# Running sums of the softmax exponentials: from VectorE to GpSimd in three of four attention layers

## The chip, the cores and the metric

The kernel runs on one core of a Trainium2 chip. The metric is the device time of one execution in microseconds (us). The core's engines are TensorE (PE in the rows; PEld is its weight load), VectorE (DVE), ScalarE (ACT), GpSimd (POOL) and SyncE (SP). They run side by side and meet only at semaphores.

## The reference, cut to what matters

The program is a chain of eight layers over x of shape [2, 1024, 128] in float32: attention and feed-forward in turn, four of each, every one followed by a residual sum and a layer norm. What matters here is the attention:

```python
scores = einsum('bhqd,bhkd->bhqk', q, k) * scale      # masked in the first two
attn   = softmax(scores, axis=-1)
out    = einsum('bhqk,bhkd->bhqd', attn, v) @ Wo
```

The first attention layer has 8 heads of width 128 with rotary embedding and a norm of q and k, and a causal mask; the second has 16 heads of width 64 and a mask that is causal for the later half of the queries; the third has 16 heads of width 8; the fourth has 8 heads of width 64 without a mask, and its keys and values are shared by the heads.

## The kernel before, in words

A **unit** is one head of one batch entry. The first layer has 16 units (4 turns of a loop, 4 units each), the second 32 (8 turns of 4), the fourth 16 (4 turns of 4). Within a unit a loop over `k` runs through 8 tiles of 128 keys. For each, TensorE computes the scores of all queries into one of two PSUM banks (`score`, L559, or L933 and L935), ScalarE takes the exponential into one of four buffers of the ring `probs` (L664 in the first layer, L1047 in the second and fourth), and TensorE multiplies with the values (`product`). Beside that, the exponentials of the 8 tiles are added up into `prob_sum` (`add_up`: L728 and L731 in the first layer, L1111 and L1116 in the others). `prob_sum` is two buffers, for even and odd units. In the first layer the tile `k` is 1024 - 128k wide, since the mask leaves nothing before it; in the second tiles 0 to 3 are 1024 wide and tiles 4 to 7 are 512, 384, 256 and 128; in the fourth all are 1024.

When a unit is through, the next one finishes it in its first steps. TensorE sums `prob_sum` over the partitions with a matmul by ones (`sums.add`, L445, waits for the last add of the unit), ScalarE copies the rows, TensorE transposes them (`sums.turn`, L457), VectorE takes the reciprocal (`sums.invert`, L465), TensorE projects the output in three groups of query tiles (`out_group`, L582 and L970) and VectorE adds each group into the residual `res` (`norm_group`, L741 and L1127). Group 0 waits for `invert`; groups 1 and 2 wait for the `norm_group` of the group in front.

VectorE also prepares units to come. In the first layer this is the rotary embedding and the norm: `sum_squares` (L690), `by_cos` (L695), `upper_by_sin` (L702) and `roots` (the eleven short steps L247 to L254, each waiting for the one in front) for the unit after the next, then `lower_by_sin` (L706), `rotate` (L711) and `norm_q` (L717) for the next. In the second and fourth it splits the queries into two parts that together hold the float32 value: `split` (a CAST, L778, and a subtraction, L782).

Nothing but the order in which the code is written and the semaphores set the order on an engine: each engine runs its queue in order. For VectorE's step `k` of a unit in the first layer:

```python
if k == 1 and not (first and u == 0):
    sums.invert(dve, *earlier, rec_sum[:, 0:TB])
add_up(turn, u, k)
if k < len(late) and not (last and u == UNITS - 1):
    late[k](*following)
if k in OUT_STEPS and not (first and u == 0):
    norm_group(*earlier, OUT_STEPS.index(k))
if k >= TURN_STEP and not (last and u >= 2):
    early[k - TURN_STEP](*later)
```

GpSimd has no work in the program.

Of the kernel before, what the change touches and what calls it, by code (L numbers as in the profile page):

```python
# [28 lines left out]
P = 128  # L29
# [66 lines left out]
def program(nc, d, out, only=None):  # L96
# [3 lines left out]
    with ctx:  # L100
# [67 lines left out]
        def add(**functions):  # L168

            stages.append(functions)  # L170
# [23 lines left out]
        def start():  # L194
# [21 lines left out]

            add(sync=sync, vector=vector, tensor=tensor, scalar=scalar)
            turn(x_tok, x_ch, loaded=True)
# [248 lines left out]
        def attention_0():  # L467
# [39 lines left out]
            def side_free(pe, t, u):  # L507
                pe.wait_ge(added.sem, added.here(t, (u + 1) * TB))

                wait(pe, t_copied, t, (u + 2) * 4 if not isinstance(t, int) else min((u + 2) * 4, UNITS * 4 * (TURNS - t)))  # L510
# [174 lines left out]
            def vector(dve):  # L685
# [36 lines left out]

                def add_up(turn, u, k):

                    dve.wait_ge(exp_done.sem, exp_done.here(turn, u * TB + k + 1))
                    src, acc = probs[:, k % RING, k * P:T], prob_sum[:, u % 2, k * P:T]
                    if k == 0:
                        nc.vector.tensor_copy(acc, src).then_inc(added.sem, 1)  # L728
                    else:
                        dve.wait_ge(added.sem, added.here(turn, u * TB + k))  # L730
                        nc.vector.tensor_tensor(acc, acc, src, ALU.add).then_inc(added.sem, 1)  # L731

                def norm_group(t, u, g):
# [11 lines left out]
                def body(turn, first=False, last=False):  # L745
                    for u in range(UNITS):
                        later, following, earlier = unit_at(turn, u, 2), unit_at(turn, u, 1), unit_at(turn, u, -1)
                        for k in range(TB):
                            if k == 1 and not (first and u == 0):
                                sums.invert(dve, *earlier, rec_sum[:, 0:TB])  # L750
                            add_up(turn, u, k)
                            if k < len(late) and not (last and u == UNITS - 1):
                                late[k](*following)
                            if k in OUT_STEPS and not (first and u == 0):
# [16 lines left out]

            add(sync=sync, tensor=tensor, scalar=scalar, vector=vector)
            post_norm()
# [10 lines left out]
        def attention_64_direct(name, heads, masked, shared, src, places, start_res):  # L784
# [278 lines left out]
            def vector(dve):  # L1063
# [42 lines left out]

                def add_up(turn, u, k):

                    dve.wait_ge(exp_done.sem, exp_done.here(turn, u * TB + k + 1))
                    if k == 1:  # L1110
                        nc.vector.tensor_tensor(prob_sum[:, u % 2, :], probs[:, 0, :], probs[:, 1, :], ALU.add  # L1111
                                                ).then_inc(summed.sem, 2)
                    elif k:
                        dve.wait_ge(summed.sem, summed.here(turn, u * TB + k))
                        part = prob_sum[:, u % 2, low_of(k):T]
                        nc.vector.tensor_tensor(part, part, probs[:, k % RING, low_of(k):T], ALU.add  # L1116
                                                ).then_inc(summed.sem, 1)

                def norm_group(t, u, g):
# [12 lines left out]
                def body(turn, first=False, last=False):  # L1132
                    for u in range(UNITS):
                        later, earlier = unit_at(turn, u, 2), unit_at(turn, u, -1)
                        project = not (last and u >= 2)
                        for j in range(PHASE):
# [32 lines left out]

            add(sync=sync, tensor=tensor, scalar=scalar, vector=vector)  # L1170

# [1293 lines left out]
        block = ctx.enter_context(nc.Block())  # L2465

        @block.sync
        def _(sp):
# [123 lines left out]
```

## Time and profile before

| | before |
|---|---|
| median of 3 runs, us | 2691.52 (2691.43 to 2695.23) |
| span of the profiled execution, us | 2688.6 |
| TensorE busy in the span | 2393.1 us, 89% |
| VectorE busy | 1545.5 us, 57% |
| ScalarE busy | 1416.8 us, 53% |
| GpSimd busy | 0.2 us |

The span runs from the first to the last instruction; the time of a run holds the launch around it too, some 2.9 us here. Busy shares are means over eight layers with different limits.

### The profile page before, as it was taken

The numbers are of one execution on the slowest core, as the hardware profiler recorded it, in microseconds if no ns is written. First come the engines' busy times: TensorE is split into PE (matmuls) and PEld (weight loads), VectorE is DVE, ScalarE is ACT, GpSimd is POOL, SyncE is SP. The second block draws the span as 40 slices with busy tenths as digits, with TensorE's granted clock in tenths as the row PEclk, the third lists the DMA queues.
The fourth block names the chain that finished last, engine by engine and source line by source line (L and its number), as shares of the span: only waits on it lengthen the run. The fifth ranks groups of instructions, "written<-read, shape, count | busy, mean of one in ns | idle before, by whom it ended". The sixth has DMA issues, their size and how long they took to land.

```text
span 2688.6 us, 38860 instructions
## 1 busy us (share of the span) xinstructions
PE 2393.1 (89%) x13263; PEld 1527.5 (57%) x13263; DVE 1545.5 (57%) x3468; ACT 1416.8 (53%) x2079; POOL 0.2 (0%) x4
## 2 busy tenths in 40 slices
PE   6999999799789999999737999789957999948997
PEld 3555555699656666666411222279944555527886
DVE  4677776422457767677685222142255666668887
ACT  3555554244245555555326999634424555535774
POOL 0000000000000000000000000000000000000000
PEclk9999999799889999999967999989977999968998
DMA  1000000000100000000000000000000000000000
GB/s 67 1 1 1 0 0 1 18 23 24 36 8 5 1 3 4 4 4 0 1 8 1 1 1 0 1 25 24 18 4 14 3 3 0 1 26 9 16 24 16
DMA packets 10963, 26.49 MB, mean 10 GB/s; under 512 B 1480, under 2 KB 4832, under 8 KB 10464
## 3 DMA queue, kind: packets, MB, share of 16 engines
q1 hardware_dynamic: 10848, 25.05, 3.0%
q8 instruction: 61, 1.00, 0.2%
q14 instruction: 54, 0.44, 0.1%
HBM read 24.00 MB, written 1.05 MB: 9 GB/s over the span
## 4 chain that ended last, share of the span: by engine, by line
PE 82%; DVE 10%; ACT 3%; issue 3%; DMA 1%; SPq 0%; DVEq 0%; ACTq 0%
PE ot L1627 13%; PE ot L957 11%; PE s L933 6%; PE s L935 5%; PE s L559 5%; PE ot L570 5%; PE mm L970 4%; PE mm L527 4%; PE ot L2105 4%; PE s L2130 4%; PE s L1617 3%; PE s L1618 3%; PE s L1619 3%; PE mm L921 2%; PE mm L923 1%
## 5 line engine op out<-in xcount | busy, mean ns | idle before, releaser
L1047 ACT ACTIVATE probs<-s,zeros 128x1024 f32<-128x1024 f32 (+4 forms) x384 | 347.2, 920 | 311.2 <-PE s L935 186.6
L1650 ACT ACTIVATE big_a<-s,big_c 128x512 f32<-128x512 f32 x384 | 261.1, 697 | 225.7 <-PE s L1619 225.1
L1627 PEld LDWEIGHTS ot<-big_c,big_a 128*128 128x128 f32 x3072 | 356.1, 192 | 12.0 <-issue 5.6
L1627 PE MATMUL ot<-big_c,big_a 128*128 128x128 f32 x3072 | 357.8, 275 | 3.6 <-DVE big_a L1675 3.6
L1116 DVE TENSOR_TENSOR big_c<-big_c,probs 128x1024 f32<-128x1024 f32 (+4 forms) x288 | 258.2, 897 | 85.7 <-ACT probs L1047 77.9
L957 PE MATMUL ot<-probs,big_c 128*64 128x512 f32 (+2 forms) x1280 | 302.9, 575 | 0.0
L2183 ACT ACTIVATE probs<-s,zeros 128x1024 f32<-128x1024 f32 x256 | 267.2, 1113 | 60.6 <-PE s L2130 59.0
L1774 DVE SCALAR_TENSOR_TENSOR res<-ot,small,res 128x128 f32<-128x128 f32 x384 | 108.1, 344 | 329.1 <-PE ot L1627 328.9
L933 PE MATMUL s<-a1d_q_rows,a1d_k_high 128*128 128x512 f32 (+3 forms) x384 | 155.1, 404 | 0.0
L232 PE MATMUL mm<-const,x_tok 128*128 128x128 f32 x144 | 36.5, 425 | 132.6 <-DVE x_tok L278 122.7
L559 PE MATMUL s<-q_ch,k_ch 128*128 128x512 f32 (+3 forms) x384 | 153.7, 500 | 0.0
L664 ACT ACTIVATE probs<-s,zeros,half 128x1024 f32<-128x1024 f32 (+7 forms) x128 | 106.7, 834 | 87.3 <-PE s L559 78.3
L2130 PE MATMUL s<-q_ch,k_ch 64*128 64x512 bf16 x512 | 143.4, 391 | 8.6 <-ACT probs L2183 6.8
L570 PE MATMUL ot<-probs 128*128 128x512 f32 (+3 forms) x384 | 148.5, 496 | 0.1
L970 PEld LDWEIGHTS mm<-out_w,o_ch 128*128 128x128 f32 x768 | 99.4, 191 | 85.4 <-issue 64.4
L957 PEld LDWEIGHTS ot<-probs,big_c 128*64 128x64 f32 x1280 | 74.8, 135 | 122.5 <-issue 102.5
L935 PE MATMUL s<-a1d_q_rows,a1d_k_low 128*128 128x512 f32 (+3 forms) x384 | 142.0, 370 | 0.0
L2105 PE MATMUL ot<-probs,wide_w 128*32 128x512 f32 x1024 | 139.2, 617 | 1.3 <-ACT probs L2183 0.4
L1127 DVE SCALAR_TENSOR_TENSOR res<-mm,rec_all,res 128x128 f32<-128x128 f32 x384 | 112.3, 345 | 46.5 <-PE mm L970 44.8
L1649 ACT ACTIVATE big_b<-s,big_c 128x512 f32<-128x512 f32 x128 | 90.8, 710 | 74.5 <-PE s L1619 55.9
L1028 ACT ACTIVATE big_c<-mm,big_b 128x512 f32<-128x512 f32 x128 | 88.1, 689 | 79.0 <-PE mm L923 78.7
L527 PE MATMUL mm<-wide_w,x_ch 128*128 128x384 f32 (+1 forms) x256 | 118.2, 546 | 11.1 <-ACT probs L634 9.5
(248 smaller groups left out, 3919.7 us busy)
## 6 DMA issues: line engine op xcount, KB each, us to landing
big_c<-in_f_w SPq DMA_DIRECT2D x24, 514.0 KB, 3.6
big_b<-in_a_dup SPq DMA_DIRECT2D x8, 258.0 KB, 2.6
wide_w<-in_a_wqkv SPq DMA_DIRECT2D x1, 1536.0 KB, 7.9
nrm_ch<-in_a_rope SPq DMA_DIRECT2D x1, 1024.0 KB, 9.9
out_w<-in_a_wo_twice SPq DMA_DIRECT2D x1, 1024.0 KB, 8.1
out<-x_tok SPq DMA_DIRECT2D x1, 1024.0 KB, 5.1
out_w<-in_f3g_w SPq DMA_DIRECT2D x1, 514.0 KB, 5.3
out_w<-in_a_wo SPq DMA_DIRECT2D x1, 512.0 KB, 10.7
```

The source lines that it names most:

```text
L559: ins = nc.tensor.matmul(dst[:, a:z], k_ch[:, b, k * P:(k + 1) * P], q_ch[:, b, a:z], start=True, stop=not own)
L570: ins = nc.tensor.matmul(ot[:, a:z], v[u][:, k, :], probs[:, k % RING, a:z], start=(k == 0), stop=(k == TB - 1 or z <= CH and k == TB // 2 ...
L933: nc.tensor.matmul(dst[:, a:z], k_over[u][:, keys], q_rows[:, u, a:z], start=True, stop=False)
L935: ins = nc.tensor.matmul(dst[:, a:z], k_under[u][:, keys], q_rows[:, u, a:z], start=False, stop=not own)
L957: ins = nc.tensor.matmul(ot[odd * DK:(odd + 1) * DK, a:z], v[:, b, k, h, :], probs[:, k % RING, a:z], start=(j == 0), stop=(k == last_key( ...
L1047: nc.scalar.activation(probs[:, k % RING, low:T], s[x][:, low:T], ACT.Exp, bias=zeros[:], scale=scale).then_inc(exp_done.sem, 1)
L1116: nc.vector.tensor_tensor(part, part, probs[:, k % RING, low_of(k):T], ALU.add).then_inc(summed.sem, 1)
L1627: ins = nc.tensor.matmul(ot[:, ((n - 1) % 2) * CH + t * D:((n - 1) % 2) * CH + (t + 1) * D], hidden[:, (n - 1) % 2, f, t * P:(t + 1) * P], ...
L1650: nc.scalar.activation(hidden[:, n % 2, f, :], banks[f], ACT.Relu, bias=bias).then_inc(h_copied.sem, 1)
L2105: ins = nc.tensor.matmul(ot[DV * h:DV * (h + 1), c * CH:(c + 1) * CH], v_one[:, b, k, h, :], probs[:, (k % 2) * G2 + h, c * CH:(c + 1) * C ...
L2130: ins = nc.tensor.matmul(s[i % 2][:, c * CH:(c + 1) * CH], k_rows[rows_of(h), b, h // 2, k * P:(k + 1) * P], q_rows[rows_of(h), b, h // 2, ...
L2183: nc.scalar.activation(probs[:, (k % 2) * G2 + h, :], s[i % 2][:], ACT.Exp, bias=zeros[:], scale=D2 ** -0.5).then_inc(exp_done.sem, 1)
```

## The change

The three `add_up` loops leave VectorE's queue and become the only work of GpSimd's. An add waits there for its exponential, and for the add in front of it; the first add of a unit also waits until TensorE has read the `prob_sum` buffer two units ago (`sums.rows_ready`). In the first layer the copy of tile 0 becomes a multiplication by a broadcast column of ones. TensorE's `sums.add` in the first layer gets a wait for `out_done`, which the order on VectorE gave before.

```diff
@@ first layer
             def side_free(pe, t, u):
                 pe.wait_ge(added.sem, added.here(t, (u + 1) * TB))
+                wait(pe, out_done, t, u * len(GROUPS))
...
                             if k == 1 and not (first and u == 0):
                                 sums.invert(dve, *earlier, rec_sum[:, 0:TB])
-                            add_up(turn, u, k)
...
+            def pool(gp):
+                def add_up(turn, u, k):
+
+                    gp.wait_ge(exp_done.sem, exp_done.here(turn, u * TB + k + 1))
+                    src, acc = probs[:, k % RING, k * P:T], prob_sum[:, u % 2, k * P:T]
+                    if k == 0:
+                        wait(gp, sums.rows_ready, turn, u - 1)
+                        nc.gpsimd.tensor_tensor(acc, src, ones_f[:].broadcast_to((P, T)), ALU.mult
+                                                ).then_inc(added.sem, 1)
+                    else:
+                        gp.wait_ge(added.sem, added.here(turn, u * TB + k))
+                        nc.gpsimd.tensor_tensor(acc, acc, src, ALU.add).then_inc(added.sem, 1)
...
@@ second and fourth layer
                                 if project and (j, x) in slots[:len(pieces[later[1]])]:
                                     add_bias(*later, slots.index((j, x)))
-                                add_up(turn, u, 2 * j + x)
...
+            def pool(gp):
+                def add_up(turn, u, k):
+
+                    gp.wait_ge(exp_done.sem, exp_done.here(turn, u * TB + k + 1))
+                    if k == 1:
+                        wait(gp, sums.rows_ready, turn, u - 1)
+                        nc.gpsimd.tensor_tensor(prob_sum[:, u % 2, :], probs[:, 0, :], probs[:, 1, :], ALU.add
+                                                ).then_inc(summed.sem, 2)
+                    elif k:
+                        gp.wait_ge(summed.sem, summed.here(turn, u * TB + k))
+                        part = prob_sum[:, u % 2, low_of(k):T]
+                        nc.gpsimd.tensor_tensor(part, part, probs[:, k % RING, low_of(k):T], ALU.add
+                                                ).then_inc(summed.sem, 1)
...
```

GpSimd's queue in the first layer, one unit of the first turn, with what each instruction waits for (`nrm` holds `prob_sum`):

```order
L772 TENSOR_TENSOR nrm<-probs,ones_f 128x1024 [waits a0_exp_done]
L776 TENSOR_TENSOR nrm<-nrm,probs 128x896 [waits a0_added,a0_exp_done]
L776 TENSOR_TENSOR nrm<-nrm,probs 128x768 [waits a0_added,a0_exp_done]
L776 TENSOR_TENSOR nrm<-nrm,probs 128x640 [waits a0_added,a0_exp_done]
L776 TENSOR_TENSOR nrm<-nrm,probs 128x512 [waits a0_added,a0_exp_done]
L776 TENSOR_TENSOR nrm<-nrm,probs 128x384 [waits a0_added,a0_exp_done]
L776 TENSOR_TENSOR nrm<-nrm,probs 128x256 [waits a0_added,a0_exp_done]
L776 TENSOR_TENSOR nrm<-nrm,probs 128x128 [waits a0_added,a0_exp_done]
```

All eight adds of a unit stand here now, one behind the other, with nothing else between them.

VectorE's queue in the first layer from the last step of `roots` to the second group, before (`big_a` and `big_b` hold the rotated q and k and the terms by sin, `stats` the reciprocals):

```order
L254 SCALAR_TENSOR_TENSOR rstd<-half,rstd 128x16
L728 COPY nrm<-probs 128x1024
L706 TENSOR_TENSOR big_b<-big_c,nrm_ch 128x16x64
L465 RECIPROCAL stats<-mm 128x2x4
L731 TENSOR_TENSOR nrm<-nrm,probs 128x896
L711 TENSOR_TENSOR big_a<-big_a,big_b 128x2048
L741 SCALAR_TENSOR_TENSOR res<-mm,stats,res 128x128 x3
L731 TENSOR_TENSOR nrm<-nrm,probs 128x768
```

The same place with the change (its lines are some rows lower in the file, L710 is L706 and so on):

```order
L257 SCALAR_TENSOR_TENSOR rstd<-half,rstd 128x16
L710 TENSOR_TENSOR big_b<-big_c,nrm_ch 128x16x64
L468 RECIPROCAL stats<-mm 128x2x4
L715 TENSOR_TENSOR big_a<-big_a,big_b 128x2048
L735 SCALAR_TENSOR_TENSOR res<-mm,stats,res 128x128 x3
```

The adds are gone from between; `lower_by_sin` (L710) stands right behind `roots`, and still ahead of the reciprocal.

VectorE's queue in the fourth layer, from the reciprocal of a unit to its second group, before (`big_c` holds `prob_sum` and the raw queries):

```order
L465 RECIPROCAL rec_all<-mm 128x2x4
L1116 TENSOR_TENSOR big_c<-big_c,probs 128x1024 x2
L778 CAST a3d_q_rows<-big_c 128x1024
L782 TENSOR_TENSOR a3d_q_rows<-big_c,a3d_q_rows 64x1024
L1127 SCALAR_TENSOR_TENSOR res<-mm,rec_all,res 128x128 x3
L1116 TENSOR_TENSOR big_c<-big_c,probs 128x1024 x2
L1127 SCALAR_TENSOR_TENSOR res<-mm,rec_all,res 128x128 x3
```

The same place with the change, where the three groups of the unit are one run of eight instructions:

```order
L468 RECIPROCAL rec_all<-mm 128x2x4
L791 CAST a3d_q_rows<-big_c 128x1024
L795 TENSOR_TENSOR a3d_q_rows<-big_c,a3d_q_rows 64x1024
L1128 SCALAR_TENSOR_TENSOR res<-mm,rec_all,res 128x128 x8
```

The two instructions of `split` stand right behind the reciprocal now, and still ahead of group 0.

## Rows read from the trace of the kernel before

**Rows 1.** The page's first part: busy us, share of the span, instructions

```profile
PE 2393.1 (89%) x13263; PEld 1527.5 (57%) x13263; DVE 1545.5 (57%) x3468; ACT 1416.8 (53%) x2079; POOL 0.2 (0%) x4
```

**Rows 2.** Windows of the three layers: length, busy by engine, granted clock, DMA

```profile
45.00:470.00 425.00, 416.77 (x1770) 243.24 (x1768) 303.83 (x535) 238.84 (x467) 0.00 (x0) 1.00 0.00 1
742.00:1345.00 603.00, 578.55 (x3135) 353.69 (x3135) 408.50 (x740) 317.68 (x447) 0.00 (x0) 0.97 0.01 3
2032.00:2395.00 363.00, 329.44 (x1577) 183.52 (x1575) 231.39 (x395) 182.37 (x212) 0.00 (x0) 0.94 0.01 2
```

**Rows 3.** Waits of TensorE in these windows: us in total, times, longest

```profile
PE mm L547 <- ACT probs L634: 4.3, 15, 0.7
...
PE mm L445 <- DVE nrm L731: 1.3, 1, 1.3
...
PE mm L970 <- DVE res L1127: 1.9, 2, 1.0
...
PE mm L921 <- DVE a3d_w_lo L782: 2.1, 1, 2.1
```

**Rows 4.** VectorE's lines in the first and fourth layer: busy us, mean ns

```profile
L731 DVE TENSOR_TENSOR nrm<-nrm,probs 128x896 f32<-128x896 f32 (+6 forms) x111 | 76.6, 690 | 65.8 <-ACT probs L664 65.8
L711 DVE TENSOR_TENSOR big_a<-big_a,big_b 128x2048 f32<-128x2048 f32 x16 | 36.5, 2284 | 0.0
...
L1116 DVE TENSOR_TENSOR big_c<-big_c,probs 128x1024 f32<-128x1024 f32 x96 | 117.5, 1224 | 40.2 <-ACT probs L1047 36.4
```

**Rows 5.** ScalarE, first layer, tiles 0 and 1: start, us

```profile
216.88 1.20 ACT L664 ACTIVATE probs<-s,zeros,half 128x1024 f32<-128x1024 f32 x1 [1.21 <-PE s L559]
...
220.12 1.10 ACT L664 ACTIVATE probs<-s,zeros,half 128x896 f32<-128x896 f32 x1 [0.42 <-PE s L559]
```

**Rows 6.** VectorE, first layer, the same unit: start, us

```profile
213.38 2.29 DVE L695 TENSOR_TENSOR big_a<-big_c,nrm_ch 128x2048 f32<-128x2048 f32 x1
...
217.26 0.17 DVE L247 TENSOR_SCALAR var_eps<-var_eps 128x16 f32<-128x16 f32 x1
...
219.35 0.17 DVE L254 SCALAR_TENSOR_TENSOR rstd<-half,rstd 128x16 f32<-128x16 f32 x1
...
220.25 1.22 DVE L706 TENSOR_TENSOR big_b<-big_c,nrm_ch 128x1024 f32<-128x1024 f32 x1
221.59 0.21 DVE L465 RECIPROCAL stats<-mm 128x8 f32<-128x8 f32 x1
```

**Rows 7.** TensorE, first layer, the same unit: transposed sums, group 0

```profile
219.92 0.38 PE L457 MATMUL mm<-const,sum_rows 128*128 128x128 f32 x2
...
223.15 0.83 PE L582 MATMUL mm<-out_w,o_ch 128*128 x6
```

**Rows 8.** ScalarE, fourth layer, tiles 1 to 3 of a unit: start, us

```profile
2208.15 1.11 ACT L1047 ACTIVATE probs<-s,zeros 128x1024 f32<-128x1024 f32 x1
...
2211.78 1.13 ACT L1047 ACTIVATE probs<-s,zeros 128x1024 f32<-128x1024 f32 x1
2212.80 0.59 ACT L1025 COPY big_c<-mm 128x512 f32<-128x512 f32 x1
2213.56 1.11 ACT L1047 ACTIVATE probs<-s,zeros 128x1024 f32<-128x1024 f32 x1 [0.17 <-PE s L935]
```

**Rows 9.** VectorE, fourth layer, the same unit: start, us

```profile
2215.85 0.69 DVE L778 CAST a3d_q_rows<-big_c 128x1024 fp32r<-128x1024 f32 x1
2216.57 1.22 DVE L782 TENSOR_TENSOR a3d_q_rows<-big_c,a3d_q_rows 64x1024 fp32r<-64x1024 f32 x1
2217.83 0.87 DVE L1127 SCALAR_TENSOR_TENSOR res<-mm,rec_all,res 128x128 f32<-128x128 f32 x3
```

**Rows 10.** TensorE, fourth layer: group 1 between two sums over partitions

```profile
2209.83 0.64 PE L445 MATMUL mm<-big_c,ones_w 128*32 128x256 f32 x8
...
2219.82 0.94 PE L970 MATMUL mm<-out_w,o_ch 128*128 x6
...
2229.45 0.64 PE L445 MATMUL mm<-big_c,ones_w 128*32 128x256 f32 x8
```

More of the change, by code:

```diff
@@ L215, in scalar @@
                 act.wait_ge(ones_ready, 1)
-            add(sync=sync, vector=vector, tensor=tensor, scalar=scalar)
+            def pool(gp):
+                gp.wait_ge(ones_ready, 1)
+            add(sync=sync, vector=vector, tensor=tensor, scalar=scalar, pool=pool)
             turn(x_tok, x_ch, loaded=True)
@@ L721, in vector @@
                 late = (lower_by_sin, rotate, norm_q)
[L723 to L731, printed above, removed]
                 def norm_group(t, u, g):
@@ L770, in vector, with body @@
                 dve.wait_ge(out_done.sem, TURNS * UNITS * len(GROUPS))
-            add(sync=sync, tensor=tensor, scalar=scalar, vector=vector)
+            def pool(gp):
[9 more added lines that the diff above has]
+                        nc.gpsimd.tensor_tensor(acc, acc, src, ALU.add).then_inc(added.sem, 1)
+                def body(turn, first=False, last=False):
+                    for u in range(UNITS):
+                        for k in range(TB):
+                            add_up(turn, u, k)
+                each_turn(gp, body, TURNS)
+            add(sync=sync, tensor=tensor, scalar=scalar, vector=vector, pool=pool)
             post_norm()
@@ L1105, in add_bias @@
                         .broadcast_to((P, tiles, 2, DK)), ALU.add).then_inc(v_copied.sem, 1)
[L1107 to L1117, printed above, removed]
                 def norm_group(t, u, g):
@@ L1168, in vector, with pool, body @@
                 dve.wait_ge(out_done.sem, out_done.here(PAIRS, 0))
-            add(sync=sync, tensor=tensor, scalar=scalar, vector=vector)
+            def pool(gp):
+                def add_up(turn, u, k):
[9 more added lines that the diff above has]
+                                                ).then_inc(summed.sem, 1)
+                def body(turn, first=False, last=False):
+                    for u in range(UNITS):
+                        for k in range(1, TB):
+                            add_up(turn, u, k)
+                each_turn(gp, body, PAIRS)
+            add(sync=sync, tensor=tensor, scalar=scalar, vector=vector, pool=pool)
         def attention_64(name, heads, masked, shared, src, start_res):
@@ L2465, in program, with _ @@
         block = ctx.enter_context(nc.Block())
+        @block.gpsimd
+        def _(gp):
+            for stage in stages:
+                if "pool" in stage:
+                    stage["pool"](gp)
         @block.sync
```

## Prediction

> **What bounds the kernel now.** The page's first part is read first: TensorE is busy for 89% of the span, VectorE for 57%, and GpSimd does nothing but 0.2 us of setting up [rows 1]. Such shares mix eight layers, so the next view is the windows of the three layers that the change touches. There TensorE is busy for 416.8 of 425, 578.6 of 603 and 329.4 of 363 us, at the full granted clock or near it, and what is missing lies mostly at the layers' ends [rows 2]. VectorE has 304, 409 and 231 us of work in them: a lighter VectorE is worth only what TensorE waits for it. The waits say how much that is. In the first layer TensorE's most frequent wait is for ScalarE; the one for the sums is a single 1.3 us, and in the other two the waits for VectorE are one or two each, of 2 us in total per line [rows 3]. So the adds, though VectorE spends some 77 us on them in the first layer alone [rows 4], are hidden behind TensorE. The question is not what their removal saves but whether they stay hidden on another engine, and whether that engine disturbs VectorE.
>
> **What is removed.** 464 VectorE instructions in 64 units: 8 in each unit of the first layer (the seven additions 690 ns in the mean), 7 in the others (1224 ns each in the fourth) [rows 4]; all of it beside TensorE's work. It gives back at most the waits that end with it. I take the 1.3 us of the first layer and call the rest, which stands behind projections, groups and weights, nothing: **-1 us**.
>
> **What an add costs on GpSimd.** No row shows GpSimd on data. The lower bound is VectorE's own 1.22 us for 1024 columns [rows 4]. A row in between is VectorE's pass over 2048 columns, 2.28 us [rows 4]: so long would an engine take that fetched its two operands one after the other. If it also wrote only after that, three passes of 1.14 us make 3.42 us, the upper bound. I take 2.28 us, since an add has two operands to fetch whatever else it does, and by width 2.0 us for 896 columns. The Trainium skill (GPSIMD Engine Reference, Performance versus the Vector engine) gives 4497 ns for an fp32 add of 2048 columns, from which 2.25 us for 1024 would be an estimate; no run here shows it yet.
>
> **Whether the adds stay hidden.** In the first layer a unit's eight adds are 4.5 times a full one, 10.3 us, and a unit is about 26.6 us (425 us for 16) [rows 2]. In the second they are 3 + 1.25 full ones, 9.7 us, of some 18.8. The fourth is the tightest: 7 x 2.28 = 16.0 us in a unit of 19.6 us, by two sums over partitions, 2209.83 and 2229.45 [rows 10]. There the chain goes: tile 1 is out at 2209.26, tile 2 at 2212.91, tile 3 at 2214.67 [rows 8]; the adds run to 2211.6, 2215.2, 2217.5, and in pairs of tiles on to about 2227.0, against the 2229.45 at which TensorE asks. Hidden, with 2 us to spare. At the layer's end nothing covers it: tiles 6 and 7 come about 1 us apart, so two adds of 2.28 behind one another in place of 1.22 end some **2 us** later, once. In the first two layers the last adds are 128 wide and cost nothing.
>
> **Whether VectorE is disturbed.** This is the disputed cost. A CAST of 1024 columns, one operand, takes VectorE 0.69 us, a subtraction with two operands 1.22 [rows 9]: it fetches two elements at a time, so it has two ways into SBUF, and two operands need both. GpSimd must get its operands in some way too. At the one end it has a way of its own, and VectorE's wait is 0. At the other it takes one of VectorE's: then an add and a VectorE instruction with two SBUF operands (or a CAST) shut each other out, and the later one waits for the whole of the earlier. The trace can't tell, with GpSimd idle. The Trainium skill (SBUF — State Buffer, Who interferes with whom) says that the second is so: a pair of ports is shared and held for a whole instruction, when VectorE has two SBUF inputs or copies at double rate; no run here shows it yet. I take the second end, because two ways that VectorE already fills leave a third to be assumed, and walk it through.
>
> First layer, one unit. VectorE begins `roots` at 217.26, and its eleven steps, 0.21 us apart, ended at 219.52 [rows 6]. (It loses the adds of tiles 5 to 7 before this and waits for GpSimd's in `by_cos` and `upper_by_sin`; the two about cancel.) Tile 0 is out at 218.08 [rows 5]; five steps are done by then, and each following step has to wait for its own predecessor, a gap in which GpSimd gets in: add 0 from 218.3 to 220.55. Four more steps; tile 1 is out at 221.22 [rows 5], add 1 from 221.35 to 223.35. The last two steps end at 223.8, `lower_by_sin` at 225.0, the reciprocal at 225.3, where it ended at 221.8 [rows 6]. The sums to invert were there from 220.3 on. TensorE's group 0, begun at 223.15 [rows 7], waits for the reciprocal: **2.1 us**. Everything behind it in TensorE's queue, the scores of tile 2 first, moves by as much, and so does the next unit: no later slack gives it back. `roots` stands ahead of 14 units that have a reciprocal (not the first, not the last): 14 x 2.1 = **29 us**.
>
> Fourth layer. The queries to split are there at 2213.39 [rows 8]. Add 2 holds until 2215.2; CAST to 2215.9; add 3 gets in, to 2218.2; the subtraction to 2219.4; group 0 of `norm_group` (0.87) to 2220.3. TensorE's group 1 stood at 2219.82 [rows 10]: **0.5 us** of wait, in 13 units (no split in the last two, no group in the first), **6.5 us**. The adds behind it end at 2228.6, still in time. In the second layer the same pair stands ahead of the same group; half of the units have two value pieces on TensorE ahead of group 1, and the adds from tile 4 on are short. I take **0**, and for the range the fourth layer's half us in 16 units, 8 us.
>
> The new wait for `out_done` is over before it is asked: group 2 ends in step 3, the sum is in the next unit's step 0. Ring buffers are no trouble either: the exponential of a tile needs the add four tiles back.
>
> Sum: -1 + 2 + 29 + 6.5 = 36.5 us on the span of 2688.6, 2725.1; with the 2.9 us by which the median stands above the span, **2728 us**.
>
> **The rivals.**
>
> *No disturbance.* GpSimd has its own way, or an instruction that follows 0.03 us behind another keeps GpSimd out, so that `roots` and the split pass in one piece. Then TensorE's queue runs as before: -1 + 2, 2693 us, within 0.2% (5 us, about what a measurement of this kernel tells from no change). For it speaks that nothing in the trace forbids it, and that the whole loss above hangs on GpSimd getting in between steps 0.21 us apart. Chance 0.30.
>
> *Only wide instructions are shut out.* The 16-column steps of `roots` pass beside an add. `lower_by_sin` then waits from 219.5 to 220.5, the reciprocal ends near 222.0, before 223.15: the first layer costs nothing, the fourth its 6.5, 2699 us. 0.09.
>
> *GpSimd is the bound.* At 3.42 us the fourth layer needs 23.9 us of adds in 19.6: 4.3 x 15 = 65 us, 2757 without any disturbance; with it 14 x 4.2 + 15 x 6.2, 2845. It decides from 2.8 us (19.6 / 7) on, at 2.5 if the split takes its 1.9 us out of the same time. 0.08.
>
> *Faster.* VectorE's lighter queue brings its reciprocals, splits and groups forward, and all the waits for it in these layers fall, 1.3 + 1.9 + 2.1 in the rows and a few smaller: 2685 us. Against it: those at the layers' ends are chains of group upon group, with no add in them. 0.05.
>
> **How the numbers follow.** Forecast 0.48, with its own range of 2712 (GpSimd at 1.9 us, 14 x 1.4, nothing in the fourth) to 2755 (at 2.7, 14 x 2.9 + 13 x 1.35, and the second layer's share). The range that leaves out only the slow GpSimd and the faster case has to reach down to no disturbance and up over the forecast's: 2690 to 2765. Faster 0.05, same 0.30, slower 0.65.
>
> **What would show it.** In the trace after: GpSimd's full adds near 2.3 us from start to start where they queue; the steps of `roots` in two or three bunches with gaps as long as an add, and TensorE's L586 (group 0) waiting for the reciprocal L468 some 2 us in most units of the first layer; in the fourth, L983 waiting for `norm_group`. No such waits and `roots` in one piece: no disturbance, and the forecast is wrong. L448 waiting for the adds in the fourth layer's middle: GpSimd is the bound. The forecast also fails if an add takes below some 1.75 us, for then `roots` is through before add 1 begins.

## The result, and the profile after

The changed kernel takes 2711.31 us (median of 4 runs, 2710.2 to 2713.04) against 2691.47 us for the kernel before on the same chip: ratio 1.0076, 95% interval 1.0062 to 1.0090, 19.8 us slower. The span of the profiled execution grew by 21.8 us, from 2688.6 to 2710.4. (A run takes 1.8 us more than its own span, as 2712.21 against 2710.4 here; the 2.9 us named for the kernel before hold the difference between two runs as well.)

In the file of the changed kernel L445 is L448, L457 is L460, L465 is L468, L559 is L563, L582 is L586, L664 is L668, L706 and L711 are L710 and L715, L778 and L782 are L791 and L795, L970 is L983, L1047 is L1060, L1127 is L1128. The page's first part, which answers to [rows 1]:

```profile
PE 2398.2 (88%) x13263; PEld 1531.5 (57%) x13263; DVE 1418.4 (52%) x3004; ACT 1415.7 (52%) x2079; POOL 879.7 (32%) x468
```

464 instructions went from VectorE to GpSimd. VectorE lost only 127 us of busy time by it, 1545.5 to 1418.4, though the 111 additions of the first layer and the 96 of the fourth alone were 194 us [rows 4]: what stayed on VectorE got longer. The windows of the three layers (length, busy time of PE, PEld, DVE, ACT and POOL, granted clock, DMA), for [rows 2]:

```profile
45.00:470.00 425.00, 410.66 (x1727) 238.92 (x1727) 288.11 (x403) 234.93 (x462) 218.91 (x122) 1.00 0.00 1
742.00:1345.00 603.00, 582.94 (x3139) 356.26 (x3137) 361.59 (x476) 318.86 (x450) 375.00 (x224) 0.97 0.02 7
2032.00:2395.00 363.00, 336.62 (x1594) 187.04 (x1594) 153.72 (x202) 181.93 (x209) 278.77 (x112) 0.95 0.01 4
```

These windows stand at fixed times and the work in them has moved, so they say only how much GpSimd is busy: most in the fourth layer, 279 of 363 us. What TensorE waits for in the first and in the fourth layer (us in total, times, longest), for [rows 3]:

```profile
PE mm L586 <- DVE stats L468: 6.8, 4, 2.8
...
PE mm L448 <- POOL nrm L776: 1.1, 1, 1.1
...
PE mm L983 <- DVE res L1128: 5.2, 15, 1.0
PE mm L448 <- POOL big_c L1181: 4.6, 2, 3.0
...
PE mm L934 <- DVE a3d_w_lo L795: 3.6, 4, 2.1
```

New are three waits of group 0 for the reciprocal (L586 for L468; the fourth, 0.4 us at the layer's end, was there before), thirteen short ones of the groups in the fourth layer (15 instead of 2), three for the split of the next turn's weights (`a3d_w_lo`, 4 instead of 1), and two for GpSimd's adds, of 3.0 us at the fourth layer's first sum and 1.6 at its last. The wait for the sums at the end of the first layer did not go away: 1.1 us for GpSimd now, where it was 1.3 for VectorE. GpSimd's own lines (busy us, mean ns), in the fourth and the second layer together and in the first:

```profile
L1181 POOL TENSOR_TENSOR big_c<-big_c,probs 128x1024 f32<-128x1024 f32 x160 | 401.4, 2509 | 39.7 <-ACT probs L1060 20.7
...
L776 POOL TENSOR_TENSOR nrm<-nrm,probs 128x896 f32<-128x896 f32 x16 | 43.0, 2688 | 18.2 <-ACT probs L668 18.1
L772 POOL TENSOR_TENSOR nrm<-probs,ones_f 128x1024 f32<-128x1024 f32 x16 | 32.2, 2011 | 77.2 <-ACT probs L668 74.7 <-PE mm L448 2.4
```

An add of 1024 columns takes 2.5 us in the mean. One of 896 columns takes 2.7, more than the wider one, so something holds it; the multiplication of tile 0 (L772) takes only 2.0. VectorE's lines show the other side, in the first layer (four lines) and in the fourth (two):

```profile
L715 DVE TENSOR_TENSOR big_a<-big_a,big_b 128x2048 f32<-128x2048 f32 x16 | 54.1, 3383 | 0.1
L735 DVE SCALAR_TENSOR_TENSOR res<-mm,stats,res 128x128 f32<-128x128 f32 x128 | 37.4, 343 | 58.8 <-PE mm L586 56.9 <-DVE big_a L715 1.7
L694 DVE TENSOR_REDUCE var_eps<-big_b 128x16 f32<-128x2048 f32 x15 | 34.3, 2286 | 66.5 <-ACT big_b L643 66.5
...
L256 DVE TENSOR_TENSOR half<-half,var_eps 128x16 f32<-128x16 f32 x45 | 24.1, 535 | 2.0 <-DVE half L255 0.5
...
L795 DVE TENSOR_TENSOR a3d_q_rows<-big_c,a3d_q_rows 64x1024 fp32r<-64x1024 f32 x16 | 48.6, 3039 | 0.5
...
L791 DVE CAST a3d_q_rows<-big_c 128x1024 fp32r<-128x1024 f32 x16 | 35.3, 2206 | 27.1 <-ACT big_c L1038 27.1
```

`rotate` went from 2284 ns [rows 4] to 3383, the 16-column steps of `roots` (L256) from 0.17 us to 535 ns in the mean, the CAST from 0.69 to 2.21 and the subtraction from 1.22 to 3.04 [rows 9]. A held instruction shows in the trace as a longer one, not as idle time. The reduction over columns (L694, 2286 ns) and the group's addition with one operand from PSUM (L735, 343 ns) are not longer than before.

**Two units of the first layer.** VectorE, first in a unit whose reciprocal is late, then in the next one, where it is not (start and duration in us):

```profile
192.04 0.42 DVE L250 TENSOR_SCALAR var_eps<-var_eps 128x16 f32<-128x16 f32 x1
...
193.33 1.91 DVE L255 SCALAR_TENSOR_TENSOR half<-rstd 128x16 f32<-128x16 f32 x1
...
196.14 0.17 DVE L256 TENSOR_TENSOR half<-half,var_eps 128x16 f32<-128x16 f32 x1 [0.28 <-DVE half L255]
...
196.56 3.04 DVE L710 TENSOR_TENSOR big_b<-big_c,nrm_ch 128x1024 f32<-128x1024 f32 x1
199.72 0.21 DVE L468 RECIPROCAL stats<-mm 128x8 f32<-128x8 f32 x1
...
220.68 0.42 DVE L250 TENSOR_SCALAR var_eps<-var_eps 128x16 f32<-128x16 f32 x1
...
222.18 1.87 DVE L256 TENSOR_TENSOR half<-half,var_eps 128x16 f32<-128x16 f32 x1
...
224.93 1.23 DVE L710 TENSOR_TENSOR big_b<-big_c,nrm_ch 128x1024 f32<-128x1024 f32 x1
226.28 0.21 DVE L468 RECIPROCAL stats<-mm 128x8 f32<-128x8 f32 x1
```

GpSimd in the same two units, add 0 and add 1 of each:

```profile
193.31 1.89 POOL L772 TENSOR_TENSOR nrm<-probs,ones_f 128x1024 f32<-128x1024 f32 x1 [0.89 <-ACT probs L668]
196.45 2.07 POOL L776 TENSOR_TENSOR nrm<-nrm,probs 128x896 f32<-128x896 f32 x1 [1.25 <-ACT probs L668]
...
222.13 1.89 POOL L772 TENSOR_TENSOR nrm<-probs,ones_f 128x1024 f32<-128x1024 f32 x1 [1.06 <-ACT probs L668]
225.19 2.90 POOL L776 TENSOR_TENSOR nrm<-nrm,probs 128x896 f32<-128x896 f32 x1 [1.17 <-ACT probs L668]
```

In both units add 0 begins just ahead of a step of `roots`, which then takes 1.9 us instead of 0.17: it waits for the whole of add 0. What follows is a close race. In the first unit add 1 begins at 196.45, and `lower_by_sin` (L710) comes 0.11 us behind it and takes 3.04 us, 1.82 more than alone; the reciprocal is late. In the second `lower_by_sin` begins at 224.93, 0.26 us ahead of add 1, and takes 1.23; now add 1 is the one that is held (2.90 instead of 2.07), and TensorE does not wait for that. TensorE's group 0 (L586) in the two units:

```profile
200.19 0.93 PE L586 MATMUL mm<-out_w,o_ch 128*128 x6 [1.72 <-DVE stats L468]
...
227.04 0.83 PE L586 MATMUL mm<-out_w,o_ch 128*128 x6
```

It waits 1.72 us in the one and not at all in the other. The start of add 1 less that of `lower_by_sin`, in us, in the fourteen units with a reciprocal to wait for (negative: add 1 is first):

```
0.35  0.35  0.35  0.29  -0.11  0.26  0.26  -0.25  0.12  0.26  0.26  0.18  0.35  -0.18
```

Three of the fourteen are lost, all by 0.25 us or less. To see where the 21.8 us arise I took the start of TensorE's sum over partitions (L448, L445 before) in each of the 64 units of both traces, and the difference, after less before. It is 1.9 us in units 0 to 4 of the first layer, 3.9 from unit 5, 6.05 from unit 8, and 10.0 from unit 14: three steps of 2.0, 2.2 and 4.1, at the units with a late reciprocal. The third step is a wait of 2.8 us and something more, which the windows around it show:

```profile
440.00:445.00 5.00, 2.18 (x9) 0.99 (x8) 4.79 (x8) 0.79 (x1) 2.08 (x1) 1.00 0.00 0
445.00:450.00 5.00, 5.00 (x15) 2.59 (x15) 3.50 (x6) 0.99 (x1) 1.36 (x1) 0.66 0.00 0
```

TensorE is busy for 2.18 of 5 us, and in the next 5 us its granted clock is 0.66 in the mean: 1.2 GHz for about 3.4 us of them, which loses 1.7 us.

The 1.9 us that are there from the first unit on are not the change's. They arise from 55.9 to 60.5 us, before GpSimd's first add at 62.1, where the same matmuls take nearly twice as long (the first scores 1.91 us against 1.02); two of the kernels below, with GpSimd's adds in all three layers, don't have them, and two with VectorE's adds in the first layer do. What brings them is open.

**A unit of the fourth layer**, VectorE from `split` to group 1, for [rows 9]:

```profile
2230.18 2.48 DVE L791 CAST a3d_q_rows<-big_c 128x1024 fp32r<-128x1024 f32 x1 [1.24 <-ACT big_c L1038]
2232.69 3.30 DVE L795 TENSOR_TENSOR a3d_q_rows<-big_c,a3d_q_rows 64x1024 fp32r<-64x1024 f32 x1
2236.03 0.87 DVE L1128 SCALAR_TENSOR_TENSOR res<-mm,rec_all,res 128x128 f32<-128x128 f32 x3
```

And TensorE, for [rows 10]:

```profile
2226.59 0.64 PE L448 MATMUL mm<-big_c,ones_w 128*32 128x256 f32 x8
...
2236.95 0.94 PE L983 MATMUL mm<-out_w,o_ch 128*128 x6 [0.30 <-DVE res L1128]
...
2246.57 0.64 PE L448 MATMUL mm<-big_c,ones_w 128*32 128x256 f32 x8
```

The CAST is held for 1.8 us, the subtraction for 2.1, group 0 ends at 2236.90, and group 1 waits 0.30 us for it. The unit is 19.98 us long where it was 19.62.

**The first unit of the fourth layer** is a case of its own. GpSimd's seven adds follow one another there almost without a pause (six of them are merged into the second row), and TensorE's sum waits for the last of them:

```profile
2066.95 2.38 POOL L1176 TENSOR_TENSOR big_c<-probs 128x1024 f32<-128x1024 f32 x1 [730.69 <-issue]
2069.47 16.00 POOL L1181 TENSOR_TENSOR big_c<-big_c,probs 128x1024 f32<-128x1024 f32 x6
...
2085.53 0.64 PE L448 MATMUL mm<-big_c,ones_w 128*32 128x256 f32 x8 [3.04 <-POOL big_c L1181]
```

From TensorE's last wait ahead of it to this sum are 24.65 us, at a mean granted clock of 0.94. In the two kernels below that have the fourth layer's adds on VectorE the same stretch takes 21.59 and 21.75, at 0.93, so the wait costs its 3.0 us. (The trace of the kernel before has 23.1 there, at 0.87.)

The whole account of the span, by the same differences: 1.9 before the first add, 8.2 in the first layer's units, 1.1 from there to the second, 1.2 in the second, 0.7 to the fourth layer's first sum, 8.0 from there to its last (6.4 from unit to unit and 1.7 at the last sum), 0.7 behind it: 21.8. The 0.7 hold the wait of 3.0 and a gain that is not the change's: in the same two kernels the way from the second layer's last sum to the fourth's first is 1.2 and 1.8 us shorter than before. What is the change's by these views is 8.2 + 1.2 + 3.0 + 8.0 = 20.4 us, beside 19.8 of the medians.

### The profile page after: what moved, and what is told of

Its sections match the earlier page's. It is cut to its first block, busy times and chain, and to the rows that moved or that the text cites. A ratio compares the mean times of both kernels' runs of the same rounds, so it can differ in the third digit from the quotient of the medians.

```text
span 2710.4 us, 38896 instructions
## 1 busy us (share of the span) xinstructions
PE 2398.2 (88%) x13263; PEld 1531.5 (57%) x13263; DVE 1418.4 (52%) x3004; ACT 1415.7 (52%) x2079; POOL 879.7 (32%) x468
## 4 chain that ended last, share of the span: by engine, by line
PE 54%; issue 31%; DVE 9%; ACT 4%; POOL 1%; DMA 1%; DVEq 0%; ACTq 0%; SPq 0%; POOLq 0%
PE ot L1648 8%; PE ot L970 7%; PE s L563 4%; PE ot L574 4%; PE s L946 4%; PE mm L531 4%; PE s L948 3%; PE mm L983 3%; PE s L1638 2%; PE s L1639 2%; PE s L1640 2%; PE mm L934 1%; PE mm L929 1%; DVE a3d_q_rows L791 1%; PE mm L448 1%
## 5 line engine op out<-in xcount | busy, mean ns | idle before, releaser
L1181 POOL TENSOR_TENSOR big_c<-big_c,probs 128x1024 f32<-128x1024 f32 (+4 forms) x288 | 539.0, 1872 | 86.2 <-ACT probs L1060 55.1
L1060 ACT ACTIVATE probs<-s,zeros 128x1024 f32<-128x1024 f32 (+4 forms) x384 | 346.9, 919 | 316.6 <-PE s L948 172.6
L1176 POOL TENSOR_TENSOR big_c<-probs 128x1024 f32<-128x1024 f32 x48 | 114.9, 2393 | 1161.9 <-issue 750.4
L970 PE MATMUL ot<-probs,big_c 128*64 128x512 f32 (+2 forms) x1280 | 303.0, 576 | 0.0
L776 POOL TENSOR_TENSOR nrm<-nrm,probs 128x896 f32<-128x896 f32 (+6 forms) x112 | 193.5, 1728 | 177.3 <-ACT probs L668 172.8
L1128 DVE SCALAR_TENSOR_TENSOR res<-mm,rec_all,res 128x128 f32<-128x128 f32 x384 | 112.4, 345 | 142.1 <-PE mm L983 140.7
L668 ACT ACTIVATE probs<-s,zeros,half 128x1024 f32<-128x1024 f32 (+7 forms) x128 | 106.5, 832 | 97.0 <-PE s L563 87.9
L563 PE MATMUL s<-q_ch,k_ch 128*128 128x512 f32 (+3 forms) x384 | 155.9, 506 | 0.0
L983 PEld LDWEIGHTS mm<-out_w,o_ch 128*128 128x128 f32 x768 | 101.5, 195 | 91.0 <-DVE res L1128 46.8
L970 PEld LDWEIGHTS ot<-probs,big_c 128*64 128x64 f32 x1280 | 74.8, 135 | 122.6 <-issue 103.6
L983 PE MATMUL mm<-out_w,o_ch 128*128 (+1 forms) x768 | 122.6, 294 | 8.4 <-DVE res L1128 7.1
```

The lines of the kernel that those rows point to most:

```text
L563: ins = nc.tensor.matmul(dst[:, a:z], k_ch[:, b, k * P:(k + 1) * P], q_ch[:, b, a:z], start=True, stop=not own)
L776: nc.gpsimd.tensor_tensor(acc, acc, src, ALU.add).then_inc(added.sem, 1)
L970: ins = nc.tensor.matmul(ot[odd * DK:(odd + 1) * DK, a:z], v[:, b, k, h, :], probs[:, k % RING, a:z], start=(j == 0), stop=(k == last_key( ...
L983: ins = nc.tensor.matmul(out_bank[:, i * D:(i + 1) * D], o_ch[:, u % 2, tile * P:(tile + 1) * P], wo[:, bass.ds((t * 2 + u % 2) * D, D)], ...
L1060: nc.scalar.activation(probs[:, k % RING, low:T], s[x][:, low:T], ACT.Exp, bias=zeros[:], scale=scale).then_inc(exp_done.sem, 1)
L1181: nc.gpsimd.tensor_tensor(part, part, probs[:, k % RING, low_of(k):T], ALU.add).then_inc(summed.sem, 1)
```

## The experiments

The growth of that difference inside each layer (last sum less first sum, us) for all kernels; the 3.0 us at the fourth layer's first sum lie ahead of it and are in no column:

```
kernel     first   second   fourth     what it is
after        8.2      1.2      8.0     the change
c_first      8.2      0.0      0.0     only the first layer's adds moved
c_second     0.0      1.1      0.0     only the second's
c_fourth     0.0      0.0      8.2     only the fourth's
e_invert     2.1      1.1      9.0     reciprocal ahead of lower_by_sin
e_split      6.5      0.0      4.2     split behind group 0
e_both       2.1      0.0      5.4     both
e_full0      6.5      1.1      8.2     add 0 as tile 0 + tile 0
e_long0     33.3      1.2      8.1     add 0 as tile 0 + a table
```

**One layer at a time.** Three kernels with the adds of one layer on GpSimd and the others back in VectorE's queue; the second and fourth layer share a function, so there each `add_up` loop asks which layer it is:

```diff
+            ON_POOL = shared          # c_second: not shared
...
+                                if not ON_POOL:
+                                    add_up(turn, u, 2 * j + x)
```

> Only the first layer's adds on GpSimd; the second and fourth as before. By the theory (a late reciprocal in a few units, where add 1 gets ahead of lower_by_sin) 6 to 10 us over the kernel before, 2698 to 2701, with TensorE's group 0 waiting for the reciprocal 6 to 7 us in 3 or 4 units. By the rival that the loss is GpSimd's slowness where the adds are tight, in the fourth layer, nothing: within 2 us of before. By the forecast's own size 29 us.

> Only the second layer's adds on GpSimd. By the theory 1 to 2 us over the kernel before (TensorE's sums are 0.05 to 0.15 us further apart in half of the units); by the rival that every layer with adds on GpSimd loses in proportion to GpSimd's busy time (375 of 873 us here), about 9 us.

> Only the fourth layer's adds on GpSimd. By the theory 9 to 11 us over the kernel before: 0.3 us in an ordinary unit and 1.0 in the first of a turn (groups late behind the split), and some 2 us at the end, where two adds of 2.4 us follow one another. By the rival that GpSimd's adds are themselves the bound there, TensorE's sum over the partitions waits for them in most units.

Measured, against 2690.3 us for the kernel before on that chip: 2695.76 for the first layer (ratio 1.0017, 1.0008 to 1.0026), 2689.74 for the second (1.0000, 0.9991 to 1.0009), 2701.88 for the fourth (1.0048, 1.0034 to 1.0062). That is 5.5, -0.6 and 11.6 us, 16.5 together beside the 19.8 of the whole. The steps of each layer are the same as in the whole (table), so the three don't act on each other, and the fourth layer, not the first, is the dearest: to its 8.2 us come 3.1 at its first sum. The 5.5 us of the first layer lie a little below the 6 to 10 that were expected, and below the 8.2 of the trace, which is that of the slowest of the eleven runs (2699.09) and has the spell at 1.2 GHz at unit 14. In it TensorE's group 0 waits for the reciprocal four times, 6.8 us, as with the whole change.

**The two engines by themselves.** The changed kernel with a measuring stage ahead of everything: GpSimd's and VectorE's instructions first alone, then side by side, each waiting for the one in front on its engine.

```diff
+            two = lambda dve: done(dve, 3, lambda: nc.vector.tensor_tensor(f, e, g, ALU.add))
...
+            reduce = lambda dve: done(dve, 4, lambda: nc.vector.tensor_reduce(within[:, 0:1], e, AX.X, ALU.add))
+            small = lambda dve: done(dve, 12, lambda: nc.vector.tensor_tensor(f[:, 0:16], e[:, 0:16], g[:, 0:16], ALU.add))
...
+            phases = [(adds(), None), ..., (None, two), ..., (adds(), two), (adds(), copy), (adds(), reduce), (adds(), small), ...]
```

> Ahead of the changed kernel stands a stage that times both engines by themselves, with 1024 columns of fp32 unless said otherwise: GpSimd adds alone (also 512 and 128 columns), the multiplication by a broadcast column alone, VectorE's addition, copy, sum over the columns and 16-column instructions alone, and then pairs of the two engines at once. By the theory of exclusion (an add and a VectorE instruction with two SBUF operands, or a copy, shut each other out): alone about 2.4 us an add, 1.9 the multiplication, 1.22 an addition, 0.69 a copy; together the two alternate, so that VectorE's additions and copies show 2.4 us more each and GpSimd's adds wait for them in turn, three of each taking about 3 x (2.4 + 1.2) = 11 us; the sums over columns (one operand) and the 16-column instructions with one operand are as fast as alone; of twelve 16-column additions about three show 2.4 us and nine show 0.17. By the rival of a shared bandwidth every instruction is stretched by a like factor, with no instruction that waits for a whole add, and the one-operand ones stretch too. By the rival of no contention nothing changes.

GpSimd's lines alone: an addition of 1024 columns with two full operands, and the multiplication by a broadcast column (mean ns behind the comma):

```profile
L233 POOL TENSOR_TENSOR big_a<-big_a 128x1024 f32<-128x1024 f32 x3 | 7.0, 2342 | 14.8 <-DVE big_b L261 14.6
...
L238 POOL TENSOR_TENSOR big_a<-big_a,ones_f 128x1024 f32<-128x1024 f32 x3 | 5.7, 1893 | 0.2
```

An addition of 512 columns takes 1264 ns and one of 128 columns 456. VectorE alone takes 1226 ns for an addition of 1024 columns, 1220 for a sum over them, 694 for a copy, 175 for an addition of 16. Side by side, with its additions (first pair), its sums over 1024 columns (third line), its 16-column additions (last line):

```profile
L233 POOL TENSOR_TENSOR big_a<-big_a 128x1024 f32<-128x1024 f32 x3 | 9.7, 3229 | 17.1 <-DVE within L248 16.9
L244 DVE TENSOR_TENSOR big_b<-big_a,big_b 128x1024 f32<-128x1024 f32 x3 | 7.7, 2571 | 0.1
...
L246 DVE TENSOR_REDUCE within<-big_a 128x1 f32<-128x1024 f32 x4 | 4.9, 1220 | 0.1
...
L247 DVE TENSOR_TENSOR big_b<-big_a,big_b 128x16 f32<-128x16 f32 x12 | 8.3, 693 | 2.8 <-POOL big_a L233 2.4
```

The additions alternate: one of GpSimd takes 3.2 us there, which is its own 2.34 and most of one of VectorE's. The copies are held in the same way (2245 ns in the mean instead of 694). The 16-column additions, far from slipping past, are 693 ns in the mean, and the longest is 2346, a whole add. Only the sums over columns, with one operand, keep their time (those over 16 columns too, 170 ns), and GpSimd keeps its own beside them (2343). The multiplication by a broadcast column holds VectorE's additions as well (2848 ns in the mean). So the exclusion that the prediction took for its forecast is shown, and the rivals without it, or with it for wide instructions alone, are out. The Trainium skill (SBUF — State Buffer, Who interferes with whom) says that whichever of the two issues first has the shared ports for the whole instruction, when VectorE reads two inputs from SBUF or copies, and that a reduction never contends on trn2; the trace agrees, with 2346 against 175 ns for the one and 1220 in both cases for the other. The estimate of 2.25 us from the Trainium skill (GPSIMD Engine Reference, Performance versus the Vector engine) stands against 2.34 measured for an addition, and 1.89 for the form with a broadcast operand.

**The order on VectorE.** If the losses come through what stands ahead of the waited-for instruction on VectorE, they must go when that instruction is put ahead, with every add left on GpSimd. In the first layer the reciprocal passes `lower_by_sin` (the `late` steps come one step of `k` later):

```diff
-                            if k < len(late) and not (last and u == UNITS - 1):
-                                late[k](*following)
+                            if 0 < k <= len(late) and not (last and u == UNITS - 1):
+                                late[k - 1](*following)
```

> The changed kernel, with VectorE's reciprocal of a unit moved ahead of lower_by_sin in the first layer (lower_by_sin, rotate and norm_q each one step later). By the theory TensorE's group 0 no longer waits for the reciprocal in units 5, 8 and 14, and the first layer is within 1 us of the kernel before, apart from 1.8 us at its very start that GpSimd has no part in: 8 us less than the changed kernel, 1.0045 of the one before. By the rival that the first layer loses to GpSimd's lateness or to a slower TensorE, the 8 us stay.

In the second and fourth layer `split` goes behind group 0:

```diff
-                            if j == 1 and project:
-                                split(*later, "q")
                             if j and not (first and u == 0):
                                 norm_group(*earlier, j - 1)
+                            if j == 1 and project:
+                                split(*later, "q")
```

> The changed kernel, with the split of the queries in the second and fourth layer moved behind norm_group of group 0. By the theory TensorE's group 1 waits no more: 0.3 us in 13 units of the fourth layer and 0.1 in half of the second's, 5 us less than the changed kernel, 1.0055 of the one before. The 0.7 us at three turns of the fourth layer (the weights' split) and the 1.7 us at its end stay. By the rival that GpSimd's adds are the bound there, nothing changes, or the sum over the partitions waits instead.

And both:

> Both of these orders together. By the theory the two losses add up and so do the cures: 13 us less than the changed kernel, 1.0025 of the one before, or 6 to 7 us over it; what is left is the end of the fourth layer, its weights' split and the layers' start. None of the theories has it faster than the kernel before by more than 1 us, since TensorE does not wait for VectorE there.

Measured: 2703.64 us for the first (ratio to before 1.0056, 1.0042 to 1.0069), 2705.15 for the second (1.0061, 1.0048 to 1.0075), 2699.79 for both (1.0041, 1.0028 to 1.0055), with 2689.66 for before on that chip. With the reciprocal ahead, the first layer's difference is flat from unit 0 to unit 13 and grows by 2.1 at unit 14, where other waits come in its place, TensorE's in the first layer:

```profile
PE mm L586 <- DVE res L735: 3.2, 3, 1.3
...
PE mm L551 <- DVE big_a L721: 0.9, 1, 0.9
```

With `split` behind group 0 the second layer's 1.2 us are gone and the fourth's 8.0 are 4.2. TensorE's waits there:

```profile
PE mm L448 <- POOL big_c L1181: 4.9, 3, 3.0
...
PE mm L934 <- DVE a3d_w_lo L795: 3.0, 2, 2.1
PE mm L983 <- DVE res L1128: 1.9, 2, 1.0
```

The groups' waits (L983) are back at the two of before [rows 3]; those for the last adds and for the split of the weights stay. So both mechanisms are shown, and order alone gives back about half of the loss: 10.1 us against before are left, where the change has 19.8, with every add still on GpSimd. Both together were expected at 6 to 7 us over before, and miss that by 3 to 4. None of the three beats the kernel before. Of what is left the sums place 2.1 us in the first layer and 5.4 in the fourth, and the 3.0 us at the fourth layer's first sum stand in all three.

**Why three units and not fourteen.** The prediction priced add 0 like an addition, 2.28 us; the measuring stage says 1.89. If that is why most units escape, a longer add 0 must bring the other units in. A first try:

```diff
-                        nc.gpsimd.tensor_tensor(acc, src, ones_f[:].broadcast_to((P, T)), ALU.mult
+                        nc.gpsimd.tensor_tensor(acc, src, src, ALU.add
```

> The changed kernel, with GpSimd's first instruction of each unit of the first layer a full addition of the tile to itself in place of the multiplication by a broadcast column (tile 0 is counted twice in the sums). One step alone took 2.34 us against 1.89. By the theory the first layer's loss is a close race: roots ends 0.1 us before tile 1 is out, so most units escape; 0.45 us more on add 0 lets add 1 in ahead of lower_by_sin in nearly all of the 14 units, 2 us each: 15 to 22 us over the changed kernel, 1.013 to 1.016 of the kernel before, with TensorE's group 0 waiting in 12 to 14 units. By the rival that the three late units are an accident of the loop's turns, nothing changes: 1.007, 3 or 4 waits.

Measured: 2708.81 us, 1.0074 (1.0061 to 1.0088), the same four waits of 6.8 us. But the instruction took 1.895 us: a tile added to itself costs GpSimd no more than the broadcast, so add 0 was not lengthened and the run decides nothing. (Its layer grows by 6.5 us and not 8.2, as that of the kernel with `split` moved does: at unit 14 the granted clock stays at 1.00 in both.) The second try adds another tile:

```diff
-                        nc.gpsimd.tensor_tensor(acc, src, ones_f[:].broadcast_to((P, T)), ALU.mult
+                        nc.gpsimd.tensor_tensor(acc, src, nrm_ch[:, 0:T], ALU.add
```

> The changed kernel, but GpSimd's first instruction of a unit in the first layer adds the cosine table to tile 0 instead of multiplying the tile by a broadcast column (so the sums hold the table as well; the output's values are changed by it). Two different full operands: in the measuring stage such an add took 2.34 us, the broadcast form 1.89. Everything else is as changed. Theory (a close race): the last step of roots, held by add 0, now ends some 0.45 us later, behind the exponential of tile 1, so that add 1 gets in front of lower_by_sin and the reciprocal is late by some 2 us in nearly every unit, 12 to 14 instead of 3. TensorE then waits for the reciprocal (group 0) 12 to 14 times, and the sum over partitions steps by 2 in most units: 20 to 28 us in the layer instead of 8, ratio to before 1.012 to 1.016. Rival (the three units are set by something else in them, such as the turn of the loop, not by the length of add 0): waits 3 or 4 times, ratio 1.0075 as with the change.

Measured: 2735.7 us against 2691.42, ratio 1.0165 (1.0151 to 1.0179), somewhat above what was expected. TensorE's wait in the first layer:

```profile
PE mm L586 <- DVE stats L468: 25.5, 14, 3.2
```

One unit of it, VectorE:

```profile
236.93 2.98 DVE L710 TENSOR_TENSOR big_b<-big_c,nrm_ch 128x1024 f32<-128x1024 f32 x1
```

and GpSimd:

```profile
233.67 2.35 POOL L772 TENSOR_TENSOR nrm<-probs,nrm_ch 128x1024 f32<-128x1024 f32 x1 [1.06 <-ACT probs L668]
236.73 2.10 POOL L776 TENSOR_TENSOR nrm<-nrm,probs 128x896 f32<-128x896 f32 x1 [0.71 <-ACT probs L668]
```

With 2.35 us for add 0, `lower_by_sin` comes 0.20 us behind add 1 here, and the start of add 1 less that of `lower_by_sin` is negative in all fourteen units:

```
-0.11  -0.12  -0.13  -0.18  -2.36  -0.20  -0.19  -0.71  -2.14  -0.19  -0.19  -0.29  -0.13  -2.34
```

In the three units of more than 2 us add 1 got in among the steps of `roots` themselves, the two bunches that the prediction drew. Fourteen units wait where three did, and 0.46 us of one instruction are worth 25 us in the layer. The layer's 33.3 us are the 25.5 of waits and, in three stretches of 30 us with a mean granted clock of 0.94, some 1.8 us that each lost by a spell at 1.2 GHz; 2.4 us were not followed.

## Why the prediction was right or wrong

The sign was right, and so was the mechanism with the two places named for it. The time lay in the range of 2690 to 2765 us, which was stretched for the rivals; it is just below the forecast's own 2712 to 2755. The size was not right: 36.5 us were summed on the span, 21.8 came, and without the 1.9 at the start, which are not the change's, 19.9. The sign to look for, waits of some 2 us in most units of the first layer, did not come: there were three in fourteen.

- **"-1 us" for the wait that goes away.** Wrong: 1.3 us became 1.1. Tile 7's add is still the last thing before the sum, now on GpSimd.
- **The price of an add, 2.28 us.** Right for additions: 2.34 alone, and 2.07 for 896 columns, where 2.0 was taken. Wrong for tile 0, whose instruction has only one full operand: 1.89. "An add has two operands to fetch whatever else it does" was the reason given, and it does not hold for a broadcast one, nor for one tile taken twice (1.895).
- **The adds stay hidden.** Right from the second unit of the fourth layer on, where TensorE's sums wait for GpSimd at the last one alone: put at 2 us, it moved by 1.7 more than the one before it. Wrong for the first unit, which the slack of "2 us to spare", read in a unit of the middle, does not describe: 3.0 us of wait that were in no term. There GpSimd is the bound, as in the rival of that name.
- **VectorE is disturbed.** Right, for the 16-column steps too (the measuring stage). That the engines meet only at semaphores, as the introduction has it, is therefore too much said: GpSimd and VectorE hold each other up without one.
- **"14 x 2.1 = 29 us" in the first layer.** This is the term that was mis-sized: 8.2 us, from three units out of the fourteen. The chain of steps is the one of the prediction, but the prediction had it end too late, for two reasons. Add 0 is 0.39 us shorter. And `roots` begins earlier against tile 0: 0.09 us ahead of its exponential (220.68 against 220.77), where it was 0.38 behind it [rows 5, 6]; the lost adds and the waits in `by_cos` and `upper_by_sin`, which "about cancel", leave 0.47. The adds gave back 1.0 us, `upper_by_sin` takes 0.5 longer (1.75 instead of 1.22), and `by_cos` waits for nothing (2.28 us against 2.29). So `lower_by_sin` starts 0.12 to 0.35 us before add 1 in eleven units, and behind it in three. With add 0 at 2.35 us the count is the predicted fourteen, 1.8 us each. The prediction named the danger, "below some 1.75 us" for an add; the point lies between 1.89 and 2.35. In a late unit the wait was sized well: 1.7 to 2.8 us against 2.1. What makes just these three units late is only partly seen. In the one shown, `roots` begins 0.10 us later against its tile than in the next unit, and one step follows 0.28 us behind the one in front instead of some 0.03. In the second such a gap of 0.27 us stands within `roots` and one of 0.54 behind it, where the loop turns; before, 0.59 stood behind it in this unit, 0.03 to 0.23 in the others. In the third, `roots` begins 0.83 us behind the start of its tile's exponential (from 0.23 ahead to 0.01 behind in the other thirteen); before, it was 1.30 there and 0.24 to 0.48 elsewhere. So the trace of before set two of the three apart already. Where the gaps come from was not tried.
- **"13 x 0.5 = 6.5 us" in the fourth layer.** The total is right, 6.4, by luck, since its parts are not: ten units of 0.3, and three of 1.0 to 1.1, the first of a turn, where TensorE also waits for the split of the weights (three new waits of 0.5). That split, like that of the queries a CAST and a subtraction, was not in the sum.
- **"0" in the second layer.** 1.2 us, by 0.04 to 0.16 in every second unit; with `split` behind group 0 it is 0.0.
- **TensorE's clock** was in no term. A stall of 2.8 us was followed by a spell at 1.2 GHz that lost 1.7 us, a fifth of what the first layer lost. The same stall is in two of the kernels above without the spell, so what decides it is open.

## What to carry to other kernels

Work moved from VectorE to GpSimd is paid for on VectorE: each instruction there with two SBUF operands, a cast or a copy, however small, can wait for a whole GpSimd instruction, so look for the short dependent chain that ends in what TensorE waits for, and put that ahead of everything wide. When a loss hangs on which of two instructions comes first, write down the margin: here it was 0.1 to 0.35 us, and a price wrong by 0.4 us, taken from another form of the instruction, made 29 us out of 8. Read the slack of what is to stay hidden in the first unit of a layer too: a chain with 2 us to spare in a middle unit was 3 us late there. A VectorE that TensorE hardly ever waits for has nothing to give by being relieved.

## What the runs showed of the hardware

- On GpSimd the second operand decides the price: 2.34 us for 1024 columns with two different tiles, 1.89 with a broadcast column, and 1.895 with the same tile twice.
- The exclusion takes no account of the width: an addition of 16 columns took up to 2346 ns beside GpSimd's adds and 175 alone.
- VectorE's sums over columns and its additions with one operand in PSUM kept their time to the nanosecond or two (1220; 343).
- A semaphore wait between two short VectorE steps, 0.03 us of idle time, is enough for a GpSimd add to get in between.
